# Cross-attention with quantised operands and a codebook feed-forward layer: the first two token tiles worked together, weight building moved into later tiles, and seven tiles turned by transposing transfers

## The chip, the cores and the metric

The kernel runs on one core of a Trainium2 chip. The metric is the device time of one execution in microseconds (us), lower is better. The engines are named as in the profile: PE (TensorE matmul), PEld (its weight loads), DVE (VectorE), ACT (ScalarE), POOL (GpSimd) and SP (SyncE, which issues the transfers).

## What is computed

```python
# x: (2, 1024, 2048), ctx: (2, 2048, 2048), all float32
def fake_quant(x, scale, zp):
    q = jnp.clip(jnp.round(x / scale + zp), 0, 255)
    return (q - zp) * scale
x = x + matmul(fake_quant(layernorm(x), s1, z1), fake_quant(ctx, s2, z2))   # per batch

x2 = layernorm(x)                                  # 2048 tokens of 2048 numbers
dots = x2 @ expand(centroids, codebooks).T         # 32 clusters
soft = softmax((dots - mean) * rsqrt(var + 1e-5) * ln_weight)
m = soft > 0.5
y = x2 @ expand(codes, codebooks).T + bias         # W is built of codebook rows named by codes
x = x + y * (any(m, over clusters)[:, None] & repeat(any(m, over tokens), 64)[None, :])
```

## The kernel before, in words

The order of the work is written out by hand for each engine, with semaphores between the engines; there is no scheduler. The 2048 tokens are 16 tiles of 128; tiles 0 to 7 belong to batch 0 and tiles 8 to 15 to batch 1.

**Stage 1** multiplies each tile of x by its batch's ctx. ctx comes from memory in pieces `(b, k, h)`: batch b, 256 rows k of 8, half h of the columns, 1 MB a piece (`load_ctx`, L515). DVE turns a piece into bytes `c8` (`quantise_ctx`, L1193), ACT (for the last k DVE) widens the bytes to float16 `q2` (`widen`), and the product of a tile is 64 matmuls of 128x512 (L990), in the four PSUM banks 0 to 3, one for each quarter n of the columns. For a tile, DVE takes statistics of x (`bn1`), POOL forms the factors (`ln1`), ACT quantises x (L787), PE turns the bytes (`turn_q1`, L965) and ACT widens them (L793). DVE adds x to each quarter of the product (`residual`, L1214), writing x1, and takes its statistics (L1217). ACT normalises x1 to x2 (L799). PE turns x2 in 16 float32 transposes of 128x128 in four groups (`turn_x2`, L974), through banks 5 and 6; ACT copies each group out as its float16 high part (`drain_hi`, L806) and DVE as the low part (`drain_lo`, L1226). From the turned tile PE computes the scores against the 32 centroids (`score`, L983 and L985), and SP stores the turned tile to memory (`store_xT`, L576) and x1 too (`store_x1`, L572).

SP's list is in one order as well: loads of x for tile t+2 and stores of x1 for tile t are in `halves` (L551), loads of batch 1's ctx for tile t+1 ahead of them in `tile` (L562).

**The start** of the program comes before that: the constants, the codes and the codebooks are loaded; DVE finds the largest absolute codebook value, with PE carrying it over the partitions (L1051, L1053); DVE writes the codebooks as two float16 parts `cbh` and `cbl`; PE builds the centroid weights (L1063). Then tile 0 is worked piece by piece as ctx arrives (`tile_by_pairs` with `between_0`, L1068): ahead of each k, PE builds some of the 16 parts of the first feed-forward weights `w0` (`build`, L1045) from one-hot rows that DVE makes of the codes (L1293), and ACT and DVE drain them (L833, L1298). The table `CHUNKS` (L294) tells which parts precede which k. Tile 1 follows in full, with the turns of tile 0 in it (`steps=LATE`), then tiles 2 to 6 in a loop, tiles 7 and 8 around the change of batch, where q2 is rewritten while tile 7 still reads it, and tiles 9 to 15.

**Stage 2** (PE's L1158) is the feed-forward product in 96 steps over `w0` and further weights that are built meanwhile (L1129). Turning tile 15 and its score lie in its steps 1 and 2. The masks of the scores are computed in DVE's step 3.

## Time and profile before

| | us |
|---|---|
| median of 3 runs | 1005.21 (1004.49 to 1007.56) |
| the profiled execution, its own time | 1005.49 |
| its span in the profile | 1003.7 |
| PE busy | 941.3 (94% of the span) |
| DVE busy | 664.9 (66%) |
| ACT busy | 344.6 (34%) |
| transfers | 196.58 MB, mean 196 GB/s |

Busy times are sums over a span in which the engines overlap. Matmuls are pipelined: the start of one and the start of the next tell what one costs, and the duration of a single one is longer than that. In a line of the timeline the first number is the start, the second the duration of the merged run, and the bracket tells how long the engine had been idle and what ended that.

### The profile page before, as it was taken

To read this page: it belongs to the slowest core of one execution; us is meant where nothing else is said; L and a number is where in the kernel's file an instruction comes from. 1 tells how busy PE (TensorE), PEld (TensorE's weight loads), DVE (VectorE), ACT (ScalarE), POOL (GpSimd) and SP (SyncE) were. 2 spreads that over 40 slices of the span, in tenths; PEclk is the share of its full clock that TensorE was granted. 3 is DMA by queue.
4 is the path that set the end of the run, shared out by engine and by line. 5 is a ranking of instruction groups with operands and counts; after the bars stand their busy time and mean duration, and the time that the engine had idled before them with its cause. 6 is when DMAs were issued, how large, how long until landed. Compare 5 with 4: busy or idle time off the path is not lost.

```text
span 1003.7 us, 13671 instructions
## 1 busy us (share of the span) xinstructions
PE 941.3 (94%) x5123; PEld 424.0 (42%) x5123; DVE 664.9 (66%) x1052; ACT 344.6 (34%) x430; POOL 54.7 (5%) x158
## 2 busy tenths in 40 slices
...
GB/s 217 411 353 286 312 289 311 227 126 210 168 209 237 219 194 210 188 188 189 201 217 188 177 247 168 126 152 121 168 119 196 158 115 168 140 175 177 96 100 78
DMA packets 67833, 196.58 MB, mean 196 GB/s; under 512 B 7712, under 2 KB 8992, under 8 KB 63392
## 3 DMA queue, kind: packets, MB, share of 16 engines
...
q8 instruction: 37, 0.61, 0.2%
...
## 4 chain that ended last, share of the span: by engine, by line
PE 74%; DMA 10%; DVE 9%; issue 3%; ACT 2%; SPq 1%; POOL 1%; DVEq 0%; ACTq 0%; POOLq 0%
PE ps L1158 57%; PE ps L990 9%; DMA r_ctx<-in_ctx 7%; PE ps L1129 5%; DVE r_big L1204 2%; DVE r_mid L1214 2%; DMA x2T_spill<-r_mid 1%; PE ps L974 1%; DVE r_mid L1226 1%; ACT r_big L817 1%; DMA r_x<-in_L_ffn_codebooks 1%; DVE stats L1217 1%; DMA r_x<-in_x 1%; DVE r_x L1293 0%; DMA r_ctx<-x2T_spill 0%
## 5 line engine op out<-in xcount | busy, mean ns | idle before, releaser
L990 PE MATMUL ps<-r_big,r_q1T 128*128 128x512 f16 x1024 | 238.9, 386 | 5.8 <-DVE r_mid L1214 3.2
L1158 PE MATMUL ps<-r_big,r_ctx 128*128 128x512 f16 x768 | 179.5, 380 | 0.9 <-DVE r_x L1472 0.9
L990 PEld LDWEIGHTS ps<-r_big,r_q1T 128*128 128x128 f16 x1024 | 99.0, 99 | 120.0 <-issue 12.4
L1158 PEld LDWEIGHTS ps<-r_big,r_ctx 128*128 128x128 f16 x768 | 68.8, 98 | 105.3 <-issue 31.7
L1158 PE MATMUL ps<-r_big,r_x 128*128 128x512 f16 x480 | 104.9, 379 | 0.8 <-issue 0.8
L1158 PE MATMUL ps<-r_big 128*128 128x512 f16 x480 | 104.9, 379 | 0.0
L1424 DVE TENSOR_TENSOR r_big<-ps,r_big 128x512 f16<-128x512 f32 x72 | 49.8, 691 | 74.4 <-ACT r_big L922 73.9
L1158 PE MATMUL ps<-w,r_ctx 128*128 128x512 f16 x384 | 87.0, 379 | 0.1
L922 ACT ACTIVATE r_big<-ps 128x512 f16<-128x512 f32 x72 | 43.0, 597 | 125.8 <-PE ps L1129 125.7
L915 ACT ACTIVATE r_q1T<-ps 128x512 f32<-128x512 f32 x32 | 19.0, 593 | 169.7 <-PE ps L1158 169.7
L1158 PEld LDWEIGHTS ps<-r_big,r_x 128*128 128x128 f16 x480 | 46.8, 98 | 57.7 <-ACT ps L898 1.3
L1158 PEld LDWEIGHTS ps<-r_big 128*128 128x128 f16 x480 | 47.0, 98 | 56.6
L1187 DVE BATCH_NORM_STATS2 stats<-r_x 128x6 f32<-128x512 f32 x64 | 40.5, 677 | 36.9 <-DMA r_x<-in_x 36.2
L799 ACT ACTIVATE r_x<-r_mid,ab 128x2048 f32<-128x2048 f32 x16 | 33.5, 2094 | 75.7 <-POOL ab L754 75.7
L1158 PEld LDWEIGHTS ps<-w,r_ctx 128*128 128x128 f16 x384 | 35.8, 98 | 48.3 <-issue 8.4
L1226 DVE TENSOR_TENSOR r_mid<-ps,r_mid 128x512 f16<-128x512 f32 x64 | 40.9, 681 | 22.8 <-ACT r_mid L806 22.8
L1508 DVE TENSOR_TENSOR r_x<-ps,r_ctx 128x512 f32<-128x512 f32 x16 | 11.0, 688 | 63.4 <-PE ps L1158 63.4
L1214 DVE SCALAR_TENSOR_TENSOR r_mid<-ps,sv,r_x 128x512 f32<-128x512 f32 x64 | 47.6, 743 | 5.9 <-ACT r_x L799 3.7
L1217 DVE BATCH_NORM_STATS2 stats<-r_mid 128x6 f32<-128x512 f32 x64 | 44.4, 694 | 2.2
L806 ACT ACTIVATE r_mid<-ps 128x512 f16<-128x512 f32 x64 | 34.5, 590 | 30.5 <-PE ps L974 25.6
L817 ACT ACTIVATE r_big<-r_big,sv 128x2048 f16<-128x2048 uint8 x22 | 42.9, 1995 | 2.0 <-DVE r_big L1204 2.0
L974 PE MATMUL ps<-id,r_x 128*128 128x128 f32 x256 | 34.8, 276 | 8.2 <-DVE r_mid L1226 5.1
(158 smaller groups left out, 1094.6 us busy)
## 6 DMA issues: line engine op xcount, KB each, us to landing
...
r_ctx<-x_spill SPq DMA_DIRECT2D x48, 256.0 KB, 3.9
out<-r_ctx SPq DMA_DIRECT2D x48, 256.0 KB, 3.6
r_mid<-codes_u SPq DMA_DIRECT2D x34, 256.0 KB, 4.7
```

The source lines that it names most:

```text
L806: nc.scalar.activation(xT[:, g // 2, 0, g % 2 * 4:g % 2 * 4 + 4, :], x_ps[g % 2].rearrange("p (k t) -> p k t", k=4), ACT.Copy).then_inc(hi ...
L817: nc.scalar.activation(q2[:, k, :, cols], c8[:, k, :, cols], ACT.Identity, bias=nz2).then_inc(q2_act, 1)
L922: nc.scalar.activation(W[link.to][:, link.k, 0, :], ps[:, link.bank, :], ACT.Copy).then_inc(w_hi, 1)
L974: mm = pe.transpose(x_ps[g % 2][:, k * P:(k + 1) * P], x2[:, (4 * g + k) * P:(4 * g + k + 1) * P], id32[:, :])
L990: return pe.matmul(ps[:, n, :], lhs[:, k, :, e], q2[:, k, e, n * NB:(n + 1) * NB], start=(k == 0 and e == 0), stop=(k == KP - 1 and e == 1))
L1129: mm = pe.matmul(ps[e * SUB:(e + 1) * SUB, link.bank, :], cb[:, 2 * link.books + e, :], hot[link.u % 4][:, e * NB:(e + 1) * NB], start=(li ...
L1158: mm = pe.matmul(ps[:, bank(n), :], x[k][:, v, :], w[:, k, u, :], start=(name == "P4" and k == 0 and i == 0), stop=(k == 7 and i == 2), sk ...
L1187: bn = nc.vector.bn_stats(stats1[:, n, :], xt[t.odd][:, n * NB:(n + 1) * NB])
L1214: nc.vector.scalar_tensor_tensor(x1[:, cols], ps[:, n, :], ss, xt[t.odd][:, cols], ALU.mult, ALU.add).then_inc(x1_written, 1)
L1217: bn = nc.vector.bn_stats(stats2[:, n, :], x1[:, cols])
L1226: nc.vector.tensor_tensor(xT[:, g // 2, 1, g % 2 * 4:g % 2 * 4 + 4, :], x_ps[g % 2].rearrange("p (k t) -> p k t", k=4), xT[:, g // 2, 0, g ...
L1424: nc.vector.tensor_tensor(w[:, link.k, 1, :], ps[:, link.bank, :], w[:, link.k, 0, :], ALU.subtract).then_inc(w_lo, 1)
```

## The change

- **Start.** SP loads ctx right behind the constants, and the codes and codebooks between later pieces. PE works tiles 0 and 1 together: for each k the 8 matmuls of tile 0 and the 8 of tile 1 (`part_of`), tile 1 in banks 4 to 7. DVE scales the weights between pieces 5 and 6, and the largest value is carried over the partitions by a POOL instruction in place of PE's two.
- **Weights.** The centroid weights are built in tile 2 (`build_cw`), the 16 parts of `w0` in tiles 3 to 6 (`build_w0`, one, five, five and five), through banks 5 and 6, which the turns use too; all 16 are drained by ACT. The turns and scores of tiles 0 to 6 are placed anew in tiles 2 to 7.
- **Batch 1's ctx.** Its pieces are loaded one tile later than before, and ACT quantises the left halves.
- **Tiles 8 to 14** are not turned by PE. ACT copies x2 as its float16 high part (`split_hi`) and DVE subtracts for the low part (`split_lo`), in SBUF; SP issues four transposing transfers for each tile, each of 128 x 1024 float16 from SBUF to SBUF (`turn`). The score of tile t is computed in tile t+2.
- **x** of tiles 10 to 15 is in three buffers in turn.
- The loops over tiles are written out.

The rest of this section is the diff, cut to its core.

```diff
-        CHUNKS = [[0, 1, 2], [3, 4, 5], [6, 7, 8], [9, 10, 11], [12, 13], [14, 15], [], []]
+        def builds(t):
+            return {3: range(0, 1), 4: range(1, 6), 5: range(6, 11), 6: range(11, 16)}.get(t, range(0))
+        def c8_by_act(b, k, h):
+            return b == 1 and h == 0
...
# SP
             load_x(Tile(0), 0)
             load_x(Tile(0), 1)
             for c, src in ((s1_c, s1), (s2_c, s2), (z1_c, z1), (z2_c, z2), (lnw_b[:, :], lnw)):
                 sp.dma_start(c, src.partition_broadcast(P)).then_inc(consts_loaded, 16)
+            load_ctx(0, 0, 0)
+            load_ctx(0, 0, 1)
+            load_x(Tile(1), 0)
+            load_x(Tile(1), 1)
+            load_ctx(0, 1, 0)
+            load_ctx(0, 1, 1)
             sp.dma_start(codes32, codes).then_inc(codes_loaded, 16)
             sp.dma_start(cent32, centroids).then_inc(cent_loaded, 16)
+            load_ctx(0, 2, 0)
+            load_ctx(0, 2, 1)
             sp.dma_start(cb32, codebooks.rearrange("c j s -> j c s")).then_inc(cb_loaded, 16)
...
+            def turn(t, h):
+                sp.wait_ge(lo_ready, t.t * 4 + 2 * h + 2)
+                if t.t > TB:
+                    sp.wait_ge(xT_stored, 16 * (t.t - 2))
+                    sp.wait_ge(score_done, t.t - 1)
+                for v in range(2):
+                    sp.dma_start_transpose(turned[t.odd][:, h, v, :, :], split[t.odd][:, v, h * D // 2:(h + 1) * D // 2]).then_inc(xT_turned, 16)
+            def split_tile(t):
+                sp.wait_ge(x1_written, t.t * 4)
+                for h in range(2):
+                    if t.t + 2 < T:
+                        load_x(Tile(t.t + 2), h)
+                for h in range(2):
+                    turn(Tile(t.t - 1), h)
+                    sp.wait_ge(x1_written, t.t * 4 + (2 * h + 2))
+                    store_x1(t, h)
+                sp.wait_ge(xT_turned, turned_by_dma(t.t))
+                sp.dma_start(xT_half[t.t], turned[1 - t.odd].rearrange("p h v k t -> p (h v k t)")).then_inc(xT_stored, 16)
...
# POOL
             ln1(Tile(1))
+            pool.wait_ge(w_abs, 1)
+            nc.gpsimd.partition_all_reduce(wmax, wpow[:, 0:1], P, bass.bass_isa.ReduceOp.max).then_inc(w_all, 1)
+            ln1(Tile(2))
...
# ACT
+            def quantise_ctx(k):
+                i, n = stage_of(1, k, 0)
+                act.wait_ge(ctx_loaded[i], n * 16)
+                q2_wait(act, 0, k, 0)
...
+                nc.scalar.activation(c8[:, k, :, 0:N // 2], stage[i], ACT.Identity, bias=z2_c,
+                                     scale=rs[:, 1:2]).then_inc(c8_act, 1)
...
+            def split_tile(t, last=False):
+                before = Tile(t.t - 1)
+                if t.t - 2 in SPLIT:
+                    act.wait_ge(lo_ready, 4 * t.t - 4)
+                normalise(before)
+                split_hi(before, 0)
+                split_hi(before, 1)
+                if not last:
+                    quantise(Tile(t.t + 1))
+                    drain_q1T(Tile(t.t + 1))
...
# PE
+            part_of(Tile(0), 0)
+            part_of(Tile(0), 1)
+            turn_q1(Tile(1))
+            pe.wait_ge(q1T_ready, 2)
+            part_of(Tile(1), 0)
+            part_of(Tile(1), 1)
+            for k in range(2, KP - 2):
+                part_of(Tile(0), k)
+                part_of(Tile(1), k)
+            part_of(Tile(0), KP - 2)
+            part_of(Tile(0), KP - 1)
+            part_of(Tile(1), KP - 2)
+            part_of(Tile(1), KP - 1)
...
+            def tile_building(t):
+                ws = builds(t.t)
+                def between(n, k):
...
+                    if (n, k) in ((0, 1), (0, 5), (1, 1)):
+                        build_w0(ws[((0, 1), (0, 5), (1, 1)).index((n, k))], t.t - 1)
+                    if (n, k) == (1, 6):
+                        pe.wait_ge(w0_drained, ws[2] + 1)
+                        turn_pair(Tile(t.t - 1), 0)
+                    if (n, k) == (2, 5):
+                        turn_pair(Tile(t.t - 1), 2)
+                    if (n, k) == (3, 3):
+                        build_w0(ws[3], t.t)
+                    if (n, k) == (3, 4):
+                        turn_q1(Tile(t.t + 1))
+                    if (n, k) == (3, 6):
+                        build_w0(ws[4], t.t)
+                    if (n, k) == (3, 7):
+                        score(Tile(t.t - 1))
...
-            tile(Tile(9), steps=LATE)
-            walk(pe, tile, 10, 13)
-            tile(Tile(14))
-            tile(Tile(15), last=True)
+            for t in range(9, 16):
+                tile(Tile(t), last=t == 15, turns=False)
...
+                        if not turns and (n, k) == (1, 3) and t.t - 2 in SPLIT:
+                            score(Tile(t.t - 2))
...
                 if n == 1:
+                    at[2] = lambda: score(Tile(14))
                     at[15] = lambda: turns(0)
...
# DVE, batch 0's pieces
             for k in range(KP):
+                quantise_ctx(0, k, 0)
+                quantise_ctx(0, k, 1)
+                if k == 0:
+                    bn1(Tile(1))
...
+                if k == 3:
+                    dve.wait_ge(cb_loaded, 16)
+                    nc.vector.tensor_reduce(wpow[:, 0:1], cb32, AX.X, ALU.max, apply_absolute_value=True).then_inc(w_abs, 1)
                 if k == 4:
+                    bn1(Tile(2))
+                if k == 5:
+                    scale_weights()
+                if k == 6:
+                    low_weights()
```

What the diff doesn't show as an order is shown here in the instructions. First PE at the start of its program, before, from the first weight part on (`r_x2` are the one-hot rows, `cbh` and `cbl` the codebook parts, `r_big` is q2, `r_q1T` the turned bytes):

```order
L1045 MATMUL ps<-r_x2,cbh 64x512 [waits q1T_ready,hot0_ready]
L1045 MATMUL ps<-r_x2,cbh 64x512
L1045 MATMUL ps<-r_x2,cbl 64x512 x2
L1045 MATMUL ps<-r_x2,cbh 64x512 [waits hot0_ready]
L1045 MATMUL ps<-r_x2,cbh 64x512
L1045 MATMUL ps<-r_x2,cbl 64x512 x2
L1045 MATMUL ps<-r_x2,cbh 64x512 [waits w0_drained_even,hot0_ready]
L1045 MATMUL ps<-r_x2,cbh 64x512
L1045 MATMUL ps<-r_x2,cbl 64x512 x2
L990 MATMUL ps<-r_big,r_q1T 128x512 [waits q2_by_act,cw_ready]
L990 MATMUL ps<-r_big,r_q1T 128x512 x3
```

And PE from its first instruction on in the changed kernel (`id16` is the identity matrix, `q1` the quantised tile):

```order
L1169 UNCONDITIONAL_BRANCH [waits barrier_Pool_Activation_PE_DVE_SP_release]
L1179 MATMUL ps<-id16,q1 128x128 [waits q1_ready,id16_ready]
L1179 MATMUL ps<-id16,q1 128x128 x7
L1209 MATMUL ps<-r_big,r_q1T 128x512 [waits q2_by_act,q1T_ready]
L1209 MATMUL ps<-r_big,r_q1T 128x512 x3
L1209 MATMUL ps<-r_big,r_q1T 128x512 [waits q2_by_act]
L1209 MATMUL ps<-r_big,r_q1T 128x512 x3
```

The products no longer stand behind the centroid weights and the first three parts of `w0`: they wait for the quantised operands alone.

SP around tile 14 before, where x1 and the turned tile are stored (`x2T_spill` is the turned tile in memory) and the first operands of stage 2 are loaded:

```order
L576 DMA x2T_spill<-r_mid 128x2048 [waits lo_ready]
L513 DMA r_x<-in_x 128x1024 [waits x1_written]
L572 DMA x1_spill<-r_mid 128x1024
L597 DMA r_ctx<-x2T_spill 128x2048 [waits xT_stored,c8_ready]
L597 DMA r_ctx<-x2T_spill 128x2048 x3
L572 DMA x1_spill<-r_mid 128x1024 [waits x1_written]
L576 DMA x2T_spill<-r_mid 128x2048 [waits lo_ready]
L572 DMA x1_spill<-r_mid 128x1024 [waits x1_written]
```

SP for tile 10 in the changed kernel:

```order
L574 DMA r_x<-in_x 128x1024 [waits x1_written]
L574 DMA r_x<-in_x 128x1024
L709 DMA_TRANSPOSE r_mid<-r_big 128x8x128 [waits score_done,xT_stored,lo_ready]
L709 DMA_TRANSPOSE r_mid<-r_big 128x8x128
L654 DMA x1_spill<-r_mid 128x1024 [waits x1_written]
L709 DMA_TRANSPOSE r_mid<-r_big 128x8x128 [waits score_done,xT_stored,lo_ready]
L709 DMA_TRANSPOSE r_mid<-r_big 128x8x128
L654 DMA x1_spill<-r_mid 128x1024 [waits x1_written]
L722 DMA x2T_spill<-r_mid 128x4096 [waits xT_turned]
```

Four transposing transfers stand between the loads of x and the stores of x1, and the store of the turned tile waits for them.

## Rows read from the trace of the kernel before

**Rows 1.** The page: busy time of each engine.
```profile
PE 941.3 (94%) x5123; PEld 424.0 (42%) x5123; DVE 664.9 (66%) x1052; ACT 344.6 (34%) x430; POOL 54.7 (5%) x158
```
**Rows 2.** Timeline of PE: start, duration, engine, line, instructions, idle time before.
```profile
26.91 0.24 PE L1063 MATMUL ps<-r_q1T,cbh 128*64 128x32 f16 x2 [6.95 <-DVE r_q1T L1283]
34.86 3.59 PE L990 MATMUL ps<-r_big,r_q1T 128*128 128x512 f16 x8
```
**Rows 3.** Timeline of DVE: tile 1's last residual.
```profile
101.18 0.75 DVE L1214 SCALAR_TENSOR_TENSOR r_mid<-ps,sv,r_x 128x512 f32<-128x512 f32 x1
```
**Rows 4.** Timeline of PE: one period of tile 13, and stage 2's first matmuls.
```profile
281.70 7.07 PE L990 MATMUL ps<-r_big,r_q1T 128*128 128x512 f16 x32
288.60 1.04 PE L974 MATMUL ps<-id,r_x 128*128 128x128 f32 x8
289.48 3.62 PE L990 MATMUL ps<-r_big,r_q1T 128*128 128x512 f16 x16
295.96 0.61 PE L965 MATMUL ps<-id,q 128*128 128x128 f16 x8
296.41 1.46 PE L990 MATMUL ps<-r_big,r_q1T 128*128 128x512 f16 x6
297.70 0.63 PE L983 MATMUL ps<-cw,r_mid 128*128 128x64 f16 x16
298.57 1.67 PE L990 MATMUL ps<-r_big,r_q1T 128*128 128x512 f16 x7
...
349.18 1.02 PE L1158 MATMUL ps<-w,r_ctx 128*128 128x512 f16 x4
```
**Rows 5.** Busy time by stretch: PE, PEld, DVE, ACT, POOL, granted clock, DMA share, GB/s.
```profile
10.00:15.00 5.00, 0.00 (x0) 0.00 (x0) 1.80 (x7) 0.31 (x1) 1.35 (x5) 1.00 0.99 188
40.00:50.00 10.00, 6.28 (x34) 2.15 (x36) 9.03 (x10) 9.20 (x8) 0.00 (x0) 1.00 1.03 410
60.00:70.00 10.00, 6.05 (x24) 1.99 (x24) 7.72 (x8) 8.69 (x6) 5.94 (x5) 0.66 0.89 309
119.00:136.00 17.00, 16.72 (x119) 8.86 (x117) 13.34 (x23) 8.21 (x7) 2.45 (x9) 1.00 0.86 305
188.00:258.00 70.00, 62.74 (x406) 32.88 (x405) 50.73 (x92) 43.19 (x33) 15.32 (x36) 0.98 0.48 169
262.00:279.00 17.00, 17.00 (x122) 9.48 (x121) 11.60 (x23) 8.32 (x7) 2.45 (x9) 1.00 0.56 188
```
**Rows 6.** Timeline of DVE: one-hot rows, batch 0's last pieces, a wait in tile 7.
```profile
29.97 1.42 DVE L1293 TENSOR_SCALAR r_x<-r_big,sv 128x1024 f16<-128x1024 uint8 x2 [3.21 <-DMA r_big<-codes_u]
72.20 2.48 DVE L1241 TENSOR_SCALAR r_big<-r_big,sv 128x2048 f16<-128x2048 uint8 x2
74.59 2.74 DVE L1204 TENSOR_SCALAR r_big<-r_ctx,sv 128x2048 uint8<-128x2048 f32 x2
195.23 1.29 DVE L1187 BATCH_NORM_STATS2 stats<-r_x 128x6 f32<-128x512 f32 x2 [3.75 <-DMA r_x<-in_x]
```
**Rows 7.** Timeline of ACT: tile 0's quantising, the first widening, one drained part.
```profile
15.63 2.09 ACT L787 ACTIVATE q<-r_x,sv 128x2048 uint8<-128x2048 f32 x1 [1.43 <-POOL sv L742]
29.76 3.88 ACT L817 ACTIVATE r_big<-r_big,sv 128x2048 f16<-128x2048 uint8 x2
33.55 1.01 ACT L833 ACTIVATE w<-ps 128x1024 f16<-128x1024 f32 x1
```
**Rows 8.** Transfers by line: size of each, and median us from issue to landing.
```profile
r_x<-in_L_ffn_codes SPq DMA_DIRECT2D x1, 256.0 KB, 7.4
```
**Rows 9.** Timeline of PE: a wait in tile 9, and one part of stage 2's weights.
```profile
241.71 1.26 PE L974 MATMUL ps<-id,r_x 128*128 128x128 f32 x8 [1.85 <-DVE r_mid L1226]
...
384.34 0.41 PE L1129 MATMUL ps<-r_q1T,cbh 128*64 128x512 f16 x2
384.89 0.82 PE L1158 MATMUL ps<-w,r_ctx 128*128 128x512 f16 x3
```
**Rows 10.** Timeline of POOL: its wait at the start.
```profile
13.46 0.14 POOL L723 IOTA sv<- 128x1 f32 x1 [12.35 <-issue]
```

More of the change, by code:

```diff
@@ L588, in load_operand @@
+            for t in range(9, 14):
+                split_tile(Tile(t))
             def load_operand(n):
```

636 lines of the change are left out of this document (432 added, 204 removed).

## The prediction

> **What bounds the kernel now.** First the page's busy times [rows 1]: PE works 941.3 of the span's 1003.7 us, no other engine over 66%. So what counts is PE's list: what is taken off it, and the idle time that is left in it. The idle time is in PE's timeline [rows 2]: the centroid weights wait until 26.91, and the first product starts at 34.86, with ACT's widened ctx ready only at 29.76 plus 1.94 [rows 7]. Tile 1's last residual is at 101.18 [rows 3], so the first two tiles cost 101.2 us, of which 2 x 64 matmuls need about 28. Then the steady state [rows 4]: a period of 16.87 us (281.70 to 298.57) in which PE never stops, and stage 2 from 349.18 on. Last the table by stretch [rows 5]: from 40 to 50 us the transfers are at share 1.03 and 410 GB/s, which is the limit at the start; at 262 to 279 us they are at 0.56.
>
> **Prices on PE** [rows 4]. 32 matmuls take 6.90 us, 0.2157 each, a tile's 64 take 13.8. Eight float32 turns take 0.88 (288.60 to 289.48), so 1.76 a tile. Turning the bytes takes 0.45, a score 0.87. A part of w0: the same four pairs of half-width matmuls take 0.55 in stage 2 (384.34 to 384.89) [rows 9]. The centroid weights take 1.9: from 26.91 [rows 2] to 28.8, when ACT drains them.
>
> **Part 1, tiles 0 and 1 together.** The end of both is set by the last piece of ctx, if neither ACT nor PE is slower than the transfers.
> - Transfers: ahead of and with the last piece go 1 MB each of x for tiles 0, 1 and 2 and 16 MB of ctx. 19 x 1.05 MB at 410 GB/s is 48.6 us. The codebooks come in runs of 256 bytes: the stretch in which they load is full at 188 GB/s [rows 5], so 5.6 us. For codes, centroids, the constants' tiny pieces and the first issue I add 5 (estimate). Together the last piece lands near 60.
> - ACT: tile 0 is quantised from 15.63 to 17.7 and, with a turn and a widening as long as those of ctx (1.94), ready near 21 [rows 7]; then 14 widenings of 1.94 and four steps for tiles 1 and 2 of about 2: done near 56. The transfers cover it, with 4 us to spare; if that is gone, each us moves the end.
> - DVE: 16 pieces of 1.3 and statistics for three tiles at 2.6 [rows 6] are 29 of 60 us; that leaves room for scaling the weights: covered.
> - PE: 16 matmuls (3.45 us) per k against 5.1 us of transfers: covered.
> - After the last piece: quantise 1.3 and widen half 1.25 on DVE [rows 6], then 24 matmuls and a turn, 5.7, and about 1 for hand-overs: **69**. Bounds: 65 if ctx is never late; 75 if the clock falls as it did between 60 and 70 us (granted 0.66, that is partly at 1.2 GHz) [rows 5], which doubles the last matmuls.
>
> The first two tiles then end 32 us earlier.
>
> **Part 2, what comes back on PE.** From there to stage 2, before: 14 tiles of 13.8 (193.3), 13 byte turns (5.9), turns of 14 tiles (24.6), 15 scores (13.1), 236.9 of 248.0 us; the rest, 11.1, is waiting, two thirds of it around the change of batch (188 to 258 us: PE 62.7 of 70 us busy) [rows 5]. Now: 193.3, 5.9, turns of 8 tiles (14.1), 14 scores (12.2), the centroid weights 1.9, 16 parts of 0.55 (8.8): **236.2**. So the weights that move out of the start (10.7) and tile 0's turn (1.8) are paid by the 7 tiles (12.3) that PE turns no more. In the start they were free, since PE was waiting anyway.
>
> **Part 3, waiting in tiles 2 to 15.** Tiles 2 and 3: byte turn 3 is drained behind two high parts and a quantising of ctx on ACT (1.2 + 2.1 + 1.94 after the turn), about 1.5 us late for tile 3; then ACT stands before ctx piece 2, and high parts and turns of tile 1 are queued behind it, about 2. Tiles 4 to 6: a tile's 17 us had 8.2 of ACT and 13.3 of DVE [rows 5]. ACT gets 2.1 for ctx (a quantising of the same size) and 5 parts of 1.0 [rows 7]: 15.3. DVE loses a piece of 1.3 and gets 5 one-hot rows of 0.71 [rows 6]: 15.6. PE has 13.8 + 0.45 + 1.76 + 0.87 + 5 x 0.55 = 19.6: covered, with small waits where part and turn share banks 5 and 6, 2. Change of batch: tile 9 has no turn of PE to wait for (1.85 us) [rows 9], but ACT has two quantisings more (4.2 us): 8 again. Then 0.5. Sum **14.5**, bounds 8 and 25 (each tile from 2 to 6 waiting once more for 2 us).
>
> **Part 4, the transposing transfers.** No row shows one. A tile now moves 1.05 MB more, in the stretch at share 0.56 of 16.87, that is 9.45 us of full transfers. Lower bound: as the wide loads, 410 GB/s: 2.6 us. The nearest row by its short runs is the codebooks', 188 GB/s: 5.6 us; I take that. 9.45 + 5.6 = 15.05 against PE's new period of 13.8 + 0.45 + 0.87 = 15.1: just covered. In time it is covered too (estimate from the order of the engines' steps): the low part is ready 8 us into the tile, the second pair goes out at 9, the score of the tile is due 19.4 us in, so 10 us for two transfers. Upper bound: the four one after the other at the slowest 256 KB load, 7.4 us [rows 8]: 30 us a tile.
>
> The Trainium skill, Advanced Engine Details and Errata, section X-Bar Transpose, says that transposing transfers on trn2 are as fast as regular ones; by it the lower bound would hold, the sum stay and rival 1 fall away. No run here shows it.
>
> **Part 5, stage 2** keeps its 654.5 us (1003.7 - 349.2) and gets the score of tile 14: +0.9. SP's list into stage 2 has the same loads; +-1.
>
> **The sum.** 69 + 236.2 + 14.5 = 319.7 for the start of stage 2, 29.5 earlier than 349.2, less 0.9: 28.6. The profiled execution took 1005.49 (span 1003.7 and 1.8 around it), 0.3 over the median of the runs. 1005.49 - 28.6 = **977**. With the bounds of parts 1 and 3 the forecast's own range is 966 to 990.
>
> **Rivals.**
> 1. *The transposing transfers become the bound of tiles 9 to 15* (ends slower). SP's list is one line: x for the next tile, the stores of x1 and of the turned tile stand behind them, and PE's score waits for them. It decides from 9.45 + 9.7 = 19.2 us a tile: 4.1 us over the period in 7 tiles eats the 28.6. At twice the codebooks' price, 11.2, the period is 20.7, 5.6 x 7 = 39 more: **1016**; at the upper bound of 29.6 us a tile, 14.5 x 7 more: 1078. For it: no row shows such a transfer, and short runs are dear. Against: the budget holds at the nearest row. The Trainium skill, VectorE: DVE Perf Modes, section The three transpose paths, gives 1309 ns for one 128x128 block of bf16 by transfer against 390 on TensorE. An estimate from it: 32 blocks a tile, one after the other, are 41.9 us, and the time would be about 1165; the trace can't tell whether blocks overlap. Chance 0.13.
> 2. *The start or the weights' tiles stall.* POOL stood 12.35 us before its IOTA [rows 10], with nothing to wait for that the profile shows; if its reduction over the partitions does the same, DVE stands in the scaling of the weights with ctx queued behind it, up to 5 us beyond its cover. And if each of tiles 3 to 6 waits once as long as DVE did for x in tile 7, 3.75 us [rows 6], that is 15 more, part of it counted. Together about 13: **990**. For it: ACT and DVE are at 80% there, each in a fixed order. Chance 0.20.
> 3. *Better than forecast*: the waits around the batch go too, since x comes earlier and tile 9 is lighter: 8 less, **968**. Chance 0.07.
>
> My forecast has 0.60. The range 965 to 999 leaves out rival 1 and a little. This kernel's measurements tell a difference of about 0.3% (3 us) from none: faster 0.85, same 0.04, slower 0.11.
>
> **What would show it.** Right: PE's first product near 23 us; transfers near 400 GB/s until 60; tile 1's last residual near 70; PE's period 15.1 us in tiles 10 to 15 with no wait at the score; stage 2 starting near 320. Wrong: PE waiting for transposing transfers at the score, or DVE for x1's store, in tiles 10 to 15 (rival 1); DVE waiting for POOL near 45 us, or ACT waiting for ctx with PE behind it in tiles 3 to 6 (rival 2).

## The result, and the profile after

The changed kernel takes 994.43 us (median of 4, 993.39 to 996.77), the kernel before beside it 1005.77 (1004.49 to 1007.56): ratio 0.9881, 95% interval 0.9865 to 0.9898. It is faster, by 11 to 12 us where 28.6 were forecast. The profiled execution took 993.39 with a span of 991.6; the rows below are of it, where no other run is named.

The page, busy time by engine, to set beside [rows 1]:

```profile
PE 930.6 (94%) x5008; PEld 408.8 (41%) x5008; DVE 647.3 (65%) x1024; ACT 363.3 (37%) x428; POOL 61.2 (6%) x159
```

PE has 10.7 us less to do, and its idle time shrank by hardly more than 1 us (62.4 to 61.0). So the start saved idle time, and other waits took its place. Where, PE's timeline tells: the first product, tile 2's first matmuls, one period of the late tiles, stage 2's first matmuls.

```profile
24.05 3.69 PE L1209 MATMUL ps<-r_big,r_q1T 128*128 128x512 f16 x8 [4.04 <-ACT r_big L961]
...
75.25 7.08 PE L1209 MATMUL ps<-r_big,r_q1T 128*128 128x512 f16 x32 [0.34 <-ACT r_q1T L939]
...
246.69 0.63 PE L1202 MATMUL ps<-cw,r_big 128*128 128x64 f16 x16 [0.15 <-DMA r_big<-r_big]
...
247.56 7.50 PE L1209 MATMUL ps<-r_big,r_q1T 128*128 128x512 f16 x34
254.89 0.61 PE L1179 MATMUL ps<-id,q 128*128 128x128 f16 x8
...
257.56 4.92 PE L1209 MATMUL ps<-r_big,r_q1T 128*128 128x512 f16 x22 [0.34 <-ACT r_q1T L939]
262.32 0.63 PE L1202 MATMUL ps<-cw,r_mid 128*128 128x64 f16 x16
...
334.80 1.46 PE L1467 MATMUL ps<-w,r_ctx 128*128 128x512 f16 x6
```

Against [rows 2, 4] the reader sees three things. The start works: first product 10.8 us earlier. The late tiles work: a period of 15.63 us (246.69 to 262.32) where 16.87 was, with none of the float32 turns in it, and a wait of 0.34 us for ACT's drained bytes at each tile's start. And stage 2 begins at 334.80, only 14.4 us earlier.

Tile 2's own start is compared on PE: the kernel before has it at 99.13, so PE gained 23.9 us there.

```profile
99.13 2.10 PE L990 MATMUL ps<-r_big,r_q1T 128*128 128x512 f16 x9
```

DVE's timeline says what became of the start's gain. The last residual of tile 1 begins at 81.01, where [rows 3] has 101.18: 20.2 us gained. (It is less than PE's 23.9, since DVE now has the residuals of both tiles to do at the end. The forecast's 32 us compared the two engines with each other: DVE's 101.2 before, PE's 69 after.) The last residual of tile 8:

```profile
229.41 0.73 DVE L1532 SCALAR_TENSOR_TENSOR r_mid<-ps,sv,r_x 128x512 f32<-128x512 f32 x1
```

Before, the same row stood at 230.16. All but 0.75 us is given back in tiles 2 to 8, which take 148.4 us instead of 129.0. Of these 19.4 us, 12.5 are PE work that was forecast (parts of w0, centroid weights, tile 0's turn); 7 are not.

Three places carry what is missing. First the start, busy time by stretch (columns as in [rows 5]):

```profile
10.00:20.00 10.00, 1.00 (x8) 0.78 (x8) 5.78 (x12) 2.40 (x2) 4.39 (x9) 1.00 1.03 416
20.00:30.00 10.00, 3.97 (x10) 1.00 (x10) 4.04 (x3) 9.96 (x6) 1.53 (x4) 1.00 1.03 306
30.00:40.00 10.00, 7.94 (x28) 2.86 (x27) 3.91 (x4) 7.67 (x5) 0.00 (x0) 0.83 1.04 293
40.00:50.00 10.00, 9.28 (x44) 4.06 (x43) 7.91 (x7) 7.58 (x4) 1.36 (x1) 1.00 1.02 391
60.00:70.00 10.00, 6.89 (x23) 2.38 (x22) 9.39 (x9) 4.60 (x3) 0.00 (x0) 0.81 0.96 383
```

The queues are full all along, but from 20 to 40 us, with the codebooks in them, they move 300 GB/s instead of 410, 2.2 MB less. DVE's timeline at the end of the start:

```profile
62.01 2.35 DVE L1591 SCALAR_TENSOR_TENSOR cbl<-w,sv,cbh 128x2048 f16<-128x2048 f32 x1
64.27 0.75 DVE L1596 TENSOR_SCALAR w<-scores,sv 128x1024 f16<-128x1024 uint8 x1
64.93 2.60 DVE L1519 TENSOR_SCALAR r_big<-r_mid,sv 128x2048 uint8<-128x2048 f32 x2
67.44 2.48 DVE L1559 TENSOR_SCALAR r_big<-r_big,sv 128x2048 f16<-128x2048 uint8 x2
```

Both last pieces are quantised and both halves widened, one after the other, behind 3.1 us of weight steps. That looks like DVE's lateness, but SP's timeline and the time from issue to landing (the transfer issued at 56.8) show that the very last piece landed only at 65.8, just before DVE came to it:

```profile
53.45 3.92 SPq L586 DMA_DIRECT2D r_mid<-in_ctx  x2
...
r_mid<-in_ctx SPq DMA_DIRECT2D x1, 1024.0 KB, 9.0
```

Second, tile 3. PE stands at tile 1's score for DVE, DVE in front of tile 4's statistics for x. Timelines of SP, DVE and PE:

```profile
97.22 0.89 SPq L574 DMA_DIRECT2D r_x<-in_x  x2
...
106.27 1.29 DVE L1496 BATCH_NORM_STATS2 stats<-r_x 128x6 f32<-128x512 f32 x2 [2.66 <-DMA r_x<-in_x]
107.48 1.27 DVE L1544 TENSOR_TENSOR w<-ps,w 128x512 f16<-128x512 f32 x2
...
108.89 1.01 PE L1202 MATMUL ps<-cw,w 128*128 128x64 f16 x16 [3.50 <-DVE w L1544]
```

The low parts (L1544) that PE wants were due much earlier; in DVE's order they stand behind statistics of an x that landed 9 us after its issue. Third, tile 4: DVE waits for the store of tile 3's x1, again with full queues, and PE stands for 1.44 us ahead of a part of w0.

```profile
129.31 0.75 DVE L1532 SCALAR_TENSOR_TENSOR r_mid<-ps,sv,r_x 128x512 f32<-128x512 f32 x1 [4.12 <-DMA x_spill<-r_mid]
...
138.48 0.41 PE L1290 MATMUL ps<-r_big,cbh 128*64 128x512 f16 x2 [1.44 <-issue]
```

```profile
110.00:120.00 10.00, 9.93 (x69) 5.60 (x65) 8.52 (x17) 6.92 (x7) 1.32 (x5) 0.92 0.98 327
120.00:130.00 10.00, 9.77 (x82) 4.82 (x81) 5.81 (x10) 7.67 (x8) 2.79 (x4) 1.00 1.01 365
246.69:262.32 15.63, 15.29 (x104) 7.50 (x105) 11.07 (x20) 7.82 (x6) 2.20 (x9) 1.00 1.09 289
```

The last row is the stretch of the transposing transfers: share 1.09, where [rows 5] has 0.56, and yet PE hardly waits.

What full queues mean for a wait is best seen in the transfers by line (size of each, median us from issue to landing), tiles 2 to 4, first of the kernel before (101 to 153 us), then of the changed one (81 to 144 us):

```profile
r_x<-in_x SPq DMA_DIRECT2D x6, 512.0 KB, 4.4
x_spill<-r_mid SPq DMA_DIRECT2D x6, 512.0 KB, 5.4
```

```profile
x_spill<-r_mid SPq DMA_DIRECT2D x5, 512.0 KB, 8.4
r_x<-in_x SPq DMA_DIRECT2D x5, 512.0 KB, 9.0
w<-codes_u SPq DMA_DIRECT2D x2, 512.0 KB, 8.2
```

### The profile page after: what moved, and what is told of

Its sections match the earlier page's. It is cut to its first block, busy times and chain, and to the rows that moved or that the text cites. A ratio compares the mean times of both kernels' runs of the same rounds, so it can differ in the third digit from the quotient of the medians.

```text
span 991.6 us, 13085 instructions
## 1 busy us (share of the span) xinstructions
PE 930.6 (94%) x5008; PEld 408.8 (41%) x5008; DVE 647.3 (65%) x1024; ACT 363.3 (37%) x428; POOL 61.2 (6%) x159
## 4 chain that ended last, share of the span: by engine, by line
PE 76%; DMA 9%; DVE 7%; ACT 3%; issue 3%; POOL 1%; SPq 1%; ACTq 0%; DVEq 0%; POOLq 0%
PE ps L1467 58%; PE ps L1209 10%; PE ps L1438 5%; DMA r_ctx<-in_ctx 5%; DMA r_x<-in_x 1%; DVE stats L1535 1%; DVE r_mid L1532 1%; ACT r_q1T L939 1%; PE ps L1188 1%; DMA x_spill<-r_mid 1%; DVE r_big L1519 1%; DMA x2T_spill<-r_mid 1%; PE ps L1202 1%; POOL sv L890 1%; DVE stats L1496 1%
## 5 line engine op out<-in xcount | busy, mean ns | idle before, releaser
L1209 PE MATMUL ps<-r_big,r_q1T 128*128 128x512 f16 x1024 | 243.5, 390 | 19.6 <-ACT r_big L961 12.1
L1209 PEld LDWEIGHTS ps<-r_big,r_q1T 128*128 128x128 f16 x1024 | 97.6, 100 | 144.1 <-issue 20.3
L1532 DVE SCALAR_TENSOR_TENSOR r_mid<-ps,sv,r_x 128x512 f32<-128x512 f32 x48 | 35.7, 743 | 29.1 <-PE ps L1209 12.8
L939 ACT ACTIVATE r_q1T<-ps,sv 128x2048 f16<-128x2048 uint8 x16 | 31.5, 1967 | 35.6 <-PE ps L1179 35.6
L945 ACT ACTIVATE r_x<-r_mid,ab 128x2048 f32<-128x2048 f32 x15 | 31.4, 2094 | 34.1 <-POOL ab L895 34.1
L1535 DVE BATCH_NORM_STATS2 stats<-r_mid 128x6 f32<-128x512 f32 x60 | 41.7, 694 | 2.1
L1467 PE MATMUL ps<-w,r_x 128*128 128x512 f16 x192 | 42.1, 379 | 0.0
L1467 PE MATMUL ps<-w,r_big 128*128 128x512 f16 x192 | 42.1, 379 | 0.0
L1438 PE MATMUL ps<-r_q1T,cbh 128*64 128x512 f16 x192 | 39.0, 403 | 1.2 <-DVE r_big L1811 1.2
```

Of the source, the lines that this page charges most:

```text
L939: nc.scalar.activation(q1T[t.odd], ps[:, q_bank(t), :].bitcast(U8), ACT.Identity, bias=nz1).then_inc(q1T_ready, 1)
L945: nc.scalar.activation(x2, x1_of(t), ACT.Identity, bias=ab2[:, 2:3], scale=ab2[:, 0:1]).then_inc(x2_ready, 1)
L1209: return pe.matmul(ps[:, main_bank(t, n), :], lhs[:, k, :, e], q2[:, k, e, n * NB:(n + 1) * NB], start=(k == 0 and e == 0), stop=(k == KP ...
L1438: mm = pe.matmul(ps[e * SUB:(e + 1) * SUB, link.bank, :], cb[:, 2 * link.books + e, :], hot[link.u % 4][:, e * NB:(e + 1) * NB], start=(li ...
L1467: mm = pe.matmul(ps[:, bank(n), :], x[k][:, v, :], w[:, k, u, :], start=(name == "P4" and k == 0 and i == 0), stop=(k == 7 and i == 2), sk ...
L1532: nc.vector.scalar_tensor_tensor(x1_of(t)[:, cols], ps[:, main_bank(t, n), :], ss, xt[x_at(t)][:, cols], ALU.mult, ALU.add).then_inc(x1_wr ...
```

## The experiments

Two questions: which half of the change falls short, and what makes the waits. The table has the start of the last residual of tiles 1, 8 and 15 in each profile (DVE's timeline), the differences, and the span. "Rest" is the span less tile 15's residual, stage 2 in all but name. Names as in the runs below.

| run | tile 1 | tile 8 | tile 15 | tiles 2-8 | tiles 9-15 | rest | span | median of runs | ratio to before (95%) |
|---|---|---|---|---|---|---|---|---|---|
| before | 101.2 | 230.2 | 349.4 | 129.0 | 119.2 | 654.3 | 1003.7 | 1005.77 | 1 |
| changed | 81.0 | 229.4 | 335.0 | 148.4 | 105.6 | 656.6 | 991.6 | 994.43 | 0.9881 (0.9865-0.9898) |
| e1 | 79.4 | 228.2 | 344.6 | 148.8 | 116.4 | 654.6 | 999.2 | 1002.04 | 0.9958 (0.9941-0.9974) |
| e2 | 101.6 | 231.6 | 337.5 | 129.9 | 105.9 | 655.3 | 992.8 | 994.54 | 0.9880 (0.9860-0.9900) |
| e3 | 79.9 | 223.9 | 330.6 | 144.1 | 106.7 | 657.0 | 987.6 | 989.53 | 0.9836 (0.9817-0.9855) |
| e4 | 78.2 | 226.2 | 331.8 | 148.0 | 105.6 | 657.3 | 989.1 | 990.89 | 0.9848 (0.9825-0.9871) |
| e5 | 80.2 | 227.1 | 333.6 | 146.9 | 106.5 | 656.9 | 990.5 | 992.05 | 0.9852 (0.9837-0.9867) |
| e6 | 82.9 | 232.2 | 338.9 | 149.3 | 106.8 | 657.4 | 996.3 | 997.74 | 0.9904 (0.9890-0.9918) |
| e7 | 81.2 | 229.8 | 336.7 | 148.7 | 106.8 | 657.0 | 993.7 | 994.94 | 0.9887 (0.9872-0.9902) |
| e8 | 80.0 | 227.8 | 333.1 | 147.8 | 105.3 | 656.5 | 989.6 | 992.69 | 0.9864 (0.9848-0.9880) |
| e9 | 81.0 | 228.9 | 332.3 | 147.9 | 103.3 | 660.5 | 992.8 | 995.16 | 0.9890 (0.9875-0.9905) |
| e10 | 83.2 | 230.1 | 336.9 | 146.9 | 106.8 | 657.7 | 994.6 | 993.77 | 0.9870 (0.9854-0.9886) |
| e11 | 81.0 | 227.1 | 330.7 | 146.1 | 103.6 | 660.4 | 991.1 | 992.46 | 0.9859 (0.9839-0.9879) |
| e12 | 76.2 | 223.9 | 331.0 | 147.8 | 107.1 | 657.1 | 988.1 | 991.78 | 0.9859 (0.9842-0.9877) |
| e13 | 82.3 | 231.0 | 336.7 | 148.7 | 105.7 | 657.6 | 994.2 | 995.28 | 0.9885 (0.9870-0.9900) |
| e14 | 80.0 | 225.0 | 331.8 | 145.0 | 106.9 | 656.7 | 988.5 | 990.94 | 0.9857 (0.9835-0.9880) |
| e15 | 81.1 | 231.0 | 334.6 | 149.9 | 103.6 | 656.7 | 991.3 | 992.13 | 0.9852 (0.9837-0.9867) |
| e16 | 80.1 | 228.1 | 331.2 | 148.0 | 103.1 | 656.6 | 987.8 | 989.57 | 0.9835 (0.9822-0.9849) |

Read it with its spread in mind. Twelve of these runs have the changed kernel's start untouched, and tile 1's residual lies between 79.4 and 83.2 in them. Two things move it. The last piece of ctx lands between 64.1 and 68.0 us, and the 24 matmuls and the turn behind it take 6.5 us in the changed kernel, e10 and e16, but 7.6 to 9.0 in the others, with the granted clock down. In the changed kernel and in e13:

```profile
70.00:75.00 5.00, 4.92 (x28) 2.29 (x28) 4.86 (x8) 1.77 (x1) 0.00 (x0) 1.00 0.40 106
70.00:76.00 6.00, 5.78 (x25) 2.35 (x26) 5.89 (x9) 0.00 (x0) 0.00 (x0) 0.72 0.34 81
```

Tiles 2 to 8 lie between 147.8 and 149.9 in the nine runs that leave their order alone. So a single profile tells a stretch to about 2 us, the start to about 4; for whole times the medians count.

### Each half alone: e1 and e2

e1, the changed kernel with

```diff
-        SPLIT = range(TB, T - 1)
+        SPLIT = range(0)
```

and the lists of tiles 8 to 15 on all engines as they were before.

> The changed kernel, but the tokens of tiles 8 to 14 are turned by PE again as before; the start in pairs and the weights built in tiles 2 to 6 stay. Theory A (the gain is short because the start and tiles 2 to 6 give back most of what the first two tiles save; the turns by transfers bring what they promise less a little): the period of tiles 10 to 15 is 16.9 us again instead of 15.6, 7 tiles of 1.25 to 1.8 us more, so 1003 to 1006 us, 0 to 3 us better than the kernel before, and the start still reaches tile 2 near 75 us. Rival B (the transposing transfers are what eats the gain): without them the time is no worse than with them, 985 to 995 us.

e2, the kernel before with only the transposing transfers of tiles 8 to 14 and the third x buffer.

> The kernel before, with only the other half of the change: tokens of tiles 8 to 14 turned by transposing transfers, third x buffer; the start one tile after the other and the weights built there, as before. Theory A: period of tiles 10 to 15 15.6 us instead of 16.9, seven tiles of it, less about 2 us in stage 2 (a score that moves there and a late first operand): 997 to 999 us, 7 to 9 us better than the kernel before. Rival B: the same as before within 2 us, or slower.

Rival B falls in both. The transfers alone bring 1.2% (12.3 us against the runs of before beside it, 1006.87), more than the 7 to 9 expected and as much as the whole change. The early tiles alone bring 0.4% (4.8 us, more than I had expected but a third of what the forecast gave them, 28.6 less 12.3). The two don't add: 4.8 + 12.3 is 17, measured are 11 to 12. Most of the overlap has its place. In tile 9 (last residual to last residual) the kernel before takes 18.9 us, e1 15.9, e2 and the changed kernel 11.9. Before, PE waited there 1.85 us [rows 9]; in e1 its longest wait in that tile is 0.69, in e2 0.34. So e1 gains 3.0 us there and e2 gains 7.0, but both together gain 7.0 and not 10: this wait is a gain that both halves claim. The other part is stage 2, 2.3 us longer in the changed kernel, 0.3 and 1.0 in the halves. The score of tile 14 is 0.9 of it, and the rest is a wait of PE for an operand, which is 0.3 us in e1 and absent in e2:

```profile
360.57 11.60 PE L1467 MATMUL ps<-w,r_ctx 128*128 128x512 f16 x53 [1.37 <-DMA r_ctx<-x2T_spill]
```

So the term for the turns was sound, and what is missing is in the start and in tiles 2 to 8.

### The start: e4, e6, e12

e4 loads the codebooks in long runs, e6 moves DVE's low weights, e12 does the first and moves all weight steps one piece of ctx earlier.

```diff
-            sp.dma_start(cb32, codebooks.rearrange("c j s -> j c s")).then_inc(cb_loaded, 16)
+            sp.dma_start(cb32, codebooks.rearrange("c j s -> (c j s)").rearrange("(p r) -> p r", p=P)).then_inc(cb_loaded, 16)
```

> The changed kernel, but the codebooks are loaded with the same bytes as 8 KB runs instead of runs of 256 bytes; the codewords then lie on wrong partitions, so the weights are not the reference's. Theory A1 (the short runs take the start's transfers from 410 to 300 GB/s between 20 and 40 us, 20 us at 100 GB/s less is 2 MB or 5 us, and the last ctx piece sets the end of tiles 0 and 1): tile 2 starts 3 to 5 us earlier than 75.3, 990 to 992 us. Rival A2 (DVE's weight steps ahead of the last pieces set the end): tile 2 starts within 1.5 us of 75.3, 993 to 995 us.

```diff
-                if k == 6:
-                    low_weights()
...
                 residual(Tile(0), n)
+            low_weights()
             quantise_ctx(1, 0, 1)
```

> The changed kernel with DVE's two steps for the low weights and the centroids' one-hot (3.1 us) moved from ahead of the last two ctx pieces to behind tile 0's residuals. Theory A2 (these steps stand ahead of the last quantising and set the end of tiles 0 and 1): tile 2 starts 2.5 to 3.1 us earlier than 75.3, tile 1's last residual about as late as before (81 us), 991.5 to 992.5 us, or less gained where DVE stays behind in tile 2. Rival A1 (the transfers set the end): tile 2 starts within 1 us of 75.3, 994 us.

e4: the stretches 20 to 30 and 30 to 40 us now move 366 and 398 GB/s (306 and 293 before). Tile 2 starts at 73.9, 1.3 us earlier than in the changed kernel's profile and earlier than in any run with the start untouched (74.4 to 78.2). The last piece landed at 63.0, ahead of the 64.1 to 68.0 of those runs. The time falls to 990.9, but its interval still touches the changed kernel's. DVE comes to the last two pieces from its weight steps, as before:

```profile
59.11 2.35 DVE L1591 SCALAR_TENSOR_TENSOR cbl<-w,sv,cbh 128x2048 f16<-128x2048 f32 x1
...
62.04 2.60 DVE L1519 TENSOR_SCALAR r_big<-r_mid,sv 128x2048 uint8<-128x2048 f32 x2
64.55 2.48 DVE L1559 TENSOR_SCALAR r_big<-r_big,sv 128x2048 f16<-128x2048 uint8 x2
```

e6: my theory A2 falls. Without the steps DVE waits for the pieces, which land just before 62.56 and 65.12, and tile 2 starts at 75.8:

```profile
62.56 1.35 DVE L1519 TENSOR_SCALAR r_big<-r_mid,sv 128x2048 uint8<-128x2048 f32 x1 [1.22 <-DMA r_mid<-in_ctx]
65.12 1.34 DVE L1519 TENSOR_SCALAR r_big<-r_mid,sv 128x2048 uint8<-128x2048 f32 x1 [1.21 <-DMA r_mid<-in_ctx]
```

What the steps cost can be read from the landing of the last piece to DVE's widening: 1.6 us in the changed kernel (65.8 to 67.44) and in e4 (63.0 to 64.55), 1.3 in e6 (65.1 to 66.39). They cost 0.3 us. And moving them costs 3 us of the whole time: behind tile 0's residuals, their 3.1 us delay tile 1's residuals, and PE then waits 2.90 us in tile 2 for ACT's bytes of tile 3, one link further down the same chain.

> Two suspected costs of the start taken away together: the codebooks in 8 KB runs (codewords then lie on wrong partitions, so the weights are not the reference's) and DVE's weight steps one ctx piece earlier. The first alone brought tile 2's start from 75.3 to 73.9 us, with DVE busy in the low weights when the last pieces had landed. Theory A (both bind, one behind the other: transfers until about 62, then DVE): tile 2 starts at 71 to 72.5 us, 988.5 to 990 us. Rival (the steps were hidden): 73.9 us and 991 us as with the wide codebooks alone.

e12: tile 2 starts at 71.9 and DVE quantises the last pieces as they land (58.72 and 61.28). That is 2 us earlier than e4, as theory A has it. But 1.7 of them are an earlier landing, which is within what the landing varies by, and 0.3 the weight steps; in e11, where the steps are moved with the short runs kept, the last piece lands at 66.0 and nothing is gained. So the transfers bind the start, and that DVE binds as well is not shown. Half of the expectation holds: the start gains 3.3 us, but the time is 991.8, not the 988.5 to 990 expected. Tile 15 takes 16.6 us instead of 15.2, with DVE's wait for the store of x1 5.90 us instead of 4.34: the end takes a part back.

### Tiles 3 and 4: e3, e5, e10, e14

```diff
+                if b == 1 and 2 <= k <= 6:
+                    sp.dma_start(stage[i][:, :, 0:64], ctx_v[b][k, h][:, :, 0:64]).then_inc(ctx_loaded[i], 16)
```

> The changed kernel, but of the second batch's ctx only 64 of 1024 columns of each half piece are loaded for pieces 2 to 6 (10 MB of transfers less, in tiles 3 to 7); what is computed from them is then not the reference's, all engine work stays. Theory A (in tiles 3 and 4 the transfers are full, so that x of tile 4 and the store of tile 3's x1 come late, 3.5 us for PE at the score of tile 1 and about as much in tile 4): the two waits go, tiles 3 and 4 end 6 to 8 us earlier, 986 to 989 us. Rival C (the order of DVE's and ACT's steps in these tiles makes the waits, the transfers are beside the point): 993 to 995 us, the same waits.

```diff
             quantise_ctx(1, 2, 1)
-            bn1_half(Tile(4), 0)
             drain_lo(Tile(1), 2)
             drain_lo(Tile(1), 3)
+            bn1_half(Tile(4), 0)
             bn1_half(Tile(4), 1)
```

> The changed kernel with one step of DVE moved in tile 3: the low parts of tile 1's groups 2 and 3 (which PE's score waits for) are taken ahead of the statistics of x of tile 4 (whose transfer is late) instead of behind them. Theory A (PE's 3.5 us at the score are the late x of tile 4, handed on by DVE's order): PE's wait there falls to under 1 us; the statistics come as late as before and with them the quantising of tile 4 on ACT, so of the 3.5 us 2 to 3.5 are gained: 991 to 992.5 us. Rival D (PE would wait for the next thing anyway, tile 4's bytes): the wait moves to the turn of tile 4's bytes or to tile 4's start, 994 us.

e3: tiles 3 and 4 shrink from 23.8 and 24.2 us to 21.3 and 22.3, 4.4 us, and the time by 5. PE's wait at the score falls from 3.50 to 1.05, DVE's wait for the store is gone, and x lands a median of 4.9 us after its issue in tiles 2 to 4 instead of 9.0. Theory A holds in kind, with two thirds of the size expected. The interval of the time lies clear of the changed kernel's. Whether x of tile 4, issued earlier, would do as much was not tried.

```profile
102.67 1.29 DVE L1499 BATCH_NORM_STATS2 stats<-r_x 128x6 f32<-128x512 f32 x2 [1.63 <-DMA r_x<-in_x]
...
105.29 0.63 PE L1205 MATMUL ps<-cw,w 128*128 128x64 f16 x16 [1.05 <-DVE w L1547]
```

e5: no wait is left at that score, but PE waits at the next place where DVE is late, the turn of tile 2's second pair:

```profile
105.39 2.68 DVE L1496 BATCH_NORM_STATS2 stats<-r_x 128x6 f32<-128x512 f32 x4 [1.22 <-DMA r_x<-in_x]
...
112.03 1.73 PE L1188 MATMUL ps<-id,r_x 128*128 128x128 f32 x8 [2.90 <-DVE r_mid L1544]
```

Tile 3 keeps its 23.8 us and tile 4 falls to 22.3, with the store of tile 1's turned tokens and ctx piece 3 behind it issued 4.6 us earlier. The time is 992.05, at the edge of what the intervals can tell from the changed kernel. e16, which has this step too, takes 148.0 us for tiles 2 to 8, as the runs without it do, so what the step is worth there is not settled. Neither theory had the place right. Two steps further:

> The changed kernel with all low parts that PE waits for taken first by DVE in tile 3: those of tile 1 ahead of the statistics of x of tile 4, and those of tile 2's first pair ahead of tile 3's first two residuals. Theory A: the 2.9 us that PE waited at the turn of tile 2's second pair in the run with one such move go too, tile 3 ends 2 to 3 us earlier, 989.5 to 991 us. Rival D (the wait only moves again, to tile 4's bytes or its x1 store): 992 us as with one move.

Rival D. The wait moved again, to tile 4's bytes (1.33) and a part of w0 (1.88); 993.8.

> Both remedies for tiles 3 and 4 together: ctx pieces 2 to 6 of the second batch cut to 64 of 1024 columns (what is computed from them is not the reference's) and the low parts of tile 1 ahead of the statistics of x of tile 4. Theory A (one cause, late transfers handed on by DVE's order): together little more than the better one alone, 988 to 989.5 us, tiles 3 and 4 at 20.5 to 21.5 us each, 1 us of waits left in each. Rival D (two causes that add): 986 to 987.5 us.

Tiles 2 to 8 take 145.0 us, against 144.1 with the small ctx alone and 146.9 with the order alone; the time, 990.9, is 4.3 under the changed kernel beside it (e13). They don't add, which is what one cause would give: late transfers, handed on by DVE's order. The time lies 1.4 us over the range of theory A.

### Tiles 9 to 15 and the end of the stage: e7, e8, e9, e15

```diff
-                        if (n, k) == steps[2] and not last:
+                        if (n, k) == (steps[2] if turns else (3, 2)) and not last:
```

> The changed kernel with the turn of the next tile's bytes six matmuls (1.3 us) earlier in tiles 9 to 14. Theory A (each tile's start waits 0.33 us for ACT's drain of these bytes, the transposing transfers are not the bound): the wait goes, period 15.3 us, 992.5 us (2 us less). Rival B (transposing transfers fill the period, 1.09 busy): the wait moves to the score, period 15.6 as before, 994.4 us.

> The changed kernel with each transposing transfer replaced by a plain transfer of the same bytes between the same places; the tokens are not turned, so scores and expert outputs are not the reference's. Theory A: only the load of the transfers changes. In tiles 10 to 15 their share falls from 1.06 to about 0.75 of the period; the period stays at 15.4 to 15.6 us and the time at 993 to 994.5 us. Rival B (the transposing transfers bound these tiles and delay stage 2's operands): period 15.1, 988 to 991 us.

e8: the period stays at 15.64 us, while the share falls from 1.03 (262 to 277 us) to:

```profile
262.00:277.00 15.00, 14.67 (x103) 7.22 (x102) 10.39 (x20) 7.33 (x5) 2.32 (x9) 1.00 0.75 270
```

So turning costs 0.28 x 15 = 4.2 us of full transfers in this stretch more than copying the same 1.05 MB a tile does (4.7 a tile over the three full periods of tiles 11 to 13), and this doesn't bind the period. e7 shows that too: its period is 15.12 us, the 15.1 of the forecast. But its tiles 10 to 14 gain 2.6 us and tile 15 takes 18.5 us instead of 15.2: there DVE and PE wait. SP's timeline of e7, then DVE's and PE's:

```profile
309.65 2.35 SPq L736 DMA_DIRECT2D r_ctx<-x2T_spill  x4
312.16 6.60 SPq L709 DMA_TRANSPOSE r_mid<-r_big  x2
...
326.10 0.75 DVE L1532 SCALAR_TENSOR_TENSOR r_mid<-ps,sv,r_x 128x512 f32<-128x512 f32 x1 [6.10 <-DMA x_spill<-r_mid]
...
324.88 0.63 PE L1202 MATMUL ps<-cw,r_mid 128*128 128x64 f16 x16 [1.96 <-issue]
```

Two transposing transfers take SP 6.6 us to issue behind four operand loads of stage 2, instead of the 3.2 of other tiles, and the stores of x1 stand behind them. (In the changed kernel the same two take 5.79 us and DVE waits 4.34 for the store, but PE loses nothing by it.) e9 puts the four loads behind tile 14's stores:

> The run with the earlier turn of the bytes had the period of 15.12 us in tiles 10 to 14 but lost it in tile 15, where DVE waited 6.1 us for the store of x1 of tile 14, which SP issued late, behind four operand loads of stage 2 and the transposing transfers. Here also those four loads are issued behind tile 14's transfers and stores. Theory E (SP's list with the operand loads ahead of the transposing transfers makes the wait in tile 15): tile 15 takes 15.1 to 15.5 us again instead of 18.45, stage 2 starts about 3 us earlier, 991 to 992.5 us. Rival F (the transposing transfers can't do a tile in 15.1 us, so a backlog grows tile by tile and shows at the end, wherever the loads stand): the wait in tile 15 stays, 994 to 995 us.

Tile 15 does take 14.7 us and its last residual comes 2.7 us earlier, at 332.3. But stage 2's first matmul is at 333.7, only 1.1 us earlier, and the time is 995.2. Two things stand behind the loads now. The bias lands late, and PE waits 1.49 us for ACT, which writes it into the banks. And the transposing transfers of tile 14 take 8.96 us to issue, so that PE waits 1.88 us at its score. Stage 2 takes 4 us longer, and the gain is gone.

```profile
319.89 3.42 SPq L736 DMA_DIRECT2D r_ctx<-x2T_spill  x4
...
326.39 8.96 SPq L709 DMA_TRANSPOSE r_big<-r_big  x2
...
341.39 0.63 PE L1202 MATMUL ps<-cw,r_big 128*128 128x64 f16 x16 [1.88 <-issue]
```

e15 spreads the loads out:

```diff
-            for n in range(4):
-                load_operand(n)
+            load_operand(0)
+            load_operand(1)
             split_tile(Tile(14))
...
+            load_operand(2)
+            split_tile(Tile(15))
+            load_operand(3)
             for n in range(6, 10):
                 for r in rows_of(n):
                     load_codes(r)
-            split_tile(Tile(15))
```

> The changed kernel with the bytes turned earlier in tiles 9 to 14 (period 15.12 us) and SP's list of the last two tiles spread out: two operand loads ahead of tile 14's transfers, one behind its stores, one behind tile 15's, and the eight code rows last. Theory E (at the end of the stage the transposing transfers queue behind stage 2's first loads): tile 15 takes 15 to 15.5 us, the score of tile 14 in stage 2 waits under 0.5 us, and the 2 to 3 us of the shorter period stay: 991 to 992.5 us. Rival F (the transposing transfers can't keep up with a period of 15.1 us): the wait comes back at tile 15 or at tile 14's score, 994 to 995.5 us.

Theory E holds: tiles 9 to 15 take 103.6 us, stage 2 keeps its 656.7, and the time is 992.1 against 995.3 beside it. Rival F falls: the transfers keep up with 15.1 us, if nothing large is put ahead of them on SP.

### Together: e11, e13, e16

e11 takes e7, e9, e10 and the earlier weight steps together, e16 takes e15 and e5; e13 is the changed kernel once more, on the chip of e14 to e16.

> The changed kernel with four orders changed: DVE's weight steps one ctx piece earlier in the start, the low parts first in tile 3 (both moves), the bytes turned earlier in tiles 9 to 14, the operand loads behind tile 14's transfers. If the gains add (start 1, tile 3 and 4 3.5 to 5, tiles 10 to 15 2 to 3): 986 to 989 us; if the waits only move: 991 to 992 us.

> The changed kernel itself once more, on the same chip as the runs beside it, to compare them with it: 993.5 to 996 us.

> The run before this one with the low parts of tile 1 first in tile 3 as well. If the gains add (2.4 and 2 to 3 us): 989 to 990.5 us; if the end of the stage takes back what comes earlier: 992 us, no better than the low parts alone.

e11 gives 992.5: with e9's list it loses 4 us in stage 2. e16 gives **989.57** (989.28 to 990.82) against 995.28 (994.08 to 996.02) for the changed kernel beside it. It beats both kernels: 5.7 us under the changed one, 1.65% under before. Its SP issues the transposing transfers of tile 14 (its first two) in 3.54 us:

```profile
324.71 3.54 SPq L709 DMA_TRANSPOSE r_big<-r_big  x2
```

## Why the prediction was wrong

The step that failed is the wait that part 3 put on tiles 2 to 15: 14.5 us forecast, 23.35 measured. It weighed the engines' budgets and not the queues, and e3 shows half of the excess to be late transfers. The second is the landing of the last piece of ctx in part 1, at 65.8 us instead of 60. The profiled time is 16.4 us over the forecast of 977. By its own terms:

| term | forecast | measured | off |
|---|---|---|---|
| tiles 0 and 1, until tile 2 starts on PE | 69 | 75.25 | +6.3 |
| tile 2 to stage 2: work 236.2, waits | 14.5 | 259.55 - 236.2 = 23.35 | +8.8 |
| stage 2 with a score | 655.4 | 656.8 | +1.4 |

- **Part 3 failed most.** Its budgets of a tile (ACT 15.3, DVE 15.6, PE 19.6, all covered) have the engines and not the queues; tiles 4 to 6 took 24.2, 21.6 and 20.9 us. The queues were at share 0.86 in tile 4 before [rows 5], with ctx, x, x1 and turned tokens in them; the change adds the code rows for w0, 512 KB each, and has x of tile 4 issued late, at 97.22, since its buffer holds tile 1's x1 until that is normalised. The rows above show what came of it: in tiles 2 to 4 an x takes 9.0 us to land instead of 4.4, and orders that assumed less passed it on to PE. e3 takes 4.4 us of it away. By its stretches the forecast had 3.5 us for tiles 2 and 3, 2 for 4 to 6, 8 around the change of batch and 0.5 behind it (together 14.0, not the 14.5 of the sum); PE's listed waits are 4.9, 4.0, 4.3 and 2.2. The last are the 0.34 us for ACT's drained bytes at each tile's start, which the forecast put at nothing; e7's earlier turn takes them away. The sum stayed inside my bound of 25. But the upper bounds of parts 1 and 3 together give 993.5, not the 990 that I wrote, so the range was drawn too narrow by its own terms. Not all of the 23.35 is settled: PE's listed waits from 75 to 335 us are 15.4 us, the granted clock (0.91, 0.92 and 0.89 in 100 to 110, 110 to 120 and 207 to 222 us) accounts for some 3, and nearly 5 I can't name.
- **Part 1 failed in one price**, the landing of the last piece: 65.8 us, not 60. I priced the codebooks' short runs at 5.6 us and one burst, and they slowed 20 us of transfers. In the two runs with 8 KB runs it landed at 63.0 and 61.3 (e4, e12), ahead of all twelve runs with the start untouched; so some 3 us of the 5.8 are the short runs, and the rest is open. Behind the landing the forecast holds: 9.25 us counted, 9.4 measured (65.85 to 75.25). Ending at the bound of 75 was luck: the clock, for which the bound was set, stayed up in the last matmuls of this run. In most others it fell (7.6 to 9.0 us for what takes 6.5), so tile 2's start reaches 78.2 (e13). That DVE has room for the weight steps was nearly right: they cost 0.3 us (e6).
- **Part 2 holds.** The period of e7, 15.12 us, is the forecast's 15.1 to the digit, 1.75 less than before, the price of a tile's turns. That e2 gains 13.3 us in tiles 9 to 15, near the 12.3 of 7 turns, is partly luck: tiles 10 to 14 gain only 1.25 each, since they wait for ACT's bytes, and tile 9 gains 7.0. The centroid weights took 1.1 us (83.13 to 84.25), not 1.9. What fell is the bargain that part 2 describes: the start's gain was to be 32 us of PE's waiting for 12.5 of PE's work, and the first two tiles gained 23.9 on PE, 20.2 at tile 1's residual.
- **Part 4 was right in its verdict, low in its price.** Per tile 4.2 to 4.7 us of full transfers over the plain copies' is, with 2.6 for 1.05 MB at 410 GB/s, 6.8 to 7.3 instead of 5.6. Rival 1 as stated is false: PE waits 0.15 us for them in tile 10. (Its case of 29.6 us a tile left out the 9.45 of the other transfers; nothing hung on that.) A smaller relative is true, at the end of the stage: behind stage 2's loads they cost 1 to 4 us (e7, e9, e12), and part 5 had only "SP's list into stage 2 has the same loads". Part 5's 1.4 us too much are PE's wait of 1.37 for an operand. The Trainium skill, Advanced Engine Details and Errata, section X-Bar Transpose, has them as fast as regular transfers. In time from issue to landing the runs agree (median 4.0 us for all 28, 3.7 for the plain copies of e8); in load on the queues they don't (1.03 against 0.75). And the estimate from 1309 ns a block (the Trainium skill, VectorE: DVE Perf Modes, section The three transpose paths), one after the other, falls: eight blocks would take 10.5 us, a transfer of eight lands in 4.0.
- **Rival 2 came nearest**, in size (990 against 993.4) and in half its mechanism. POOL did stand after its reduction, 8.95 us (below), but DVE never waited for it. The tiles that stalled most were 3 and 4, once each, not 3 to 6. They stalled for x and for x1's store, not with ACT waiting for ctx, which was to be its sign.

```profile
44.54 1.36 POOL L907 PARTITION_ALL_REDUCE sv<-wpow  x1 [22.77 <-DVE wpow L1619]
54.85 0.18 POOL L874 TENSOR_TENSOR sv<-sv 128x1 f32<-128x1 f32 x1 [8.95 <-issue]
```
